# Perceiver layer on one core: one even order for the sampled attention, diagonal context products, rates with stationary weights

## The chip, the cores and the metric

The kernel runs on one NeuronCore of a Trainium2 chip. The metric is the device time of one execution in microseconds (us). Before the change it is 1106.15 us, the median of 3 runs (1105.52 to 1107.12). A core has five engines with queues of their own: TensorE (PE; its weight loads are listed apart, as PEld), VectorE (DVE), ScalarE (ACT), GpSimd (POOL) and SyncE (SP, which here issues transfers). They work at the same time and wait for one another at semaphores.

## The reference

Sixty-four sequences of 32 queries (D = 512, 16 heads of 32) go through a sampled cross attention over 257 context rows, then a chunked recurrent attention with rates, then a mixture of 8 experts. The change touches the first two.

```python
# sampled attention: each query reads 5 positions of the context, by linear interpolation
K = ctx @ Wk.T + bk; V = ctx @ Wv.T + bv; Qp = x @ Wq.T + bq
off = Qp @ Woff.T + boff                        # (B, 32, 16 heads, 5)
loc = mod(ref + off + arange(32), lens)         # ref = -3 .. 1
kg, vg = interp(K, loc), interp(V, loc)         # 5 samples per query and head
w = softmax(sum(Q * kg) * scale)                # over the 5 samples
x1 = x + (sum(w * vg)) @ Wo.T + bo
# recurrent attention, chunks of 16 tokens, on h = layernorm(x1)
lr = softplus(h @ Wlr + 0.001)                  # "rates", (B, L, 16, 2)
q, k, v = short_conv(h @ Wq), short_conv(h @ Wk), short_conv(h @ Wv)
for chunk in chunks: ...                        # softmaxes over q, k; two steps of W_in, W_out
x2 = x1 + o @ Wo
# experts: out = x2 + expert[argmax(gate)](layernorm(x2))
```

## The kernel before, in words

Everything is float32. A float32 matmul shows in the profile as two PE instructions, each with a weight load. The 64 sequences are taken in 8 groups (NG) of 8; a group of the attention is 4 pairs of sequences (PAIRS), numbered j = 0 to 3. A sequence only needs a window of W = 44 of its context rows, since samples lie near the query.

`project_phase` (lines 294 to 563) makes queries and offsets, and the keys and half of the values of group 0. `attend_window_phase` (lines 836 to 1155) is the sampled attention. Each engine has a function `group(t, last)` that lists its work in a fixed order, written out by hand; `n` is the next group and `n.next()` the one after it. There is no planner. Work on later groups is mixed into group t to keep PE fed:

- `values(n, j)`: 4 matmuls of 512 columns (L986) for pair j of the next group; DVE adds the bias and writes V (L909).
- `keys(n.next(), e)`: 4 matmuls of 352 columns (L974) for feature block e of the group after that; ACT writes K (L1074). Keys and values share the two PSUM banks of `ps_kv`, alternating.
- `scores(t, j)`: 32 matmuls with 32 stationary columns and 20 moving ones (L998), into two alternating banks. DVE multiplies them by the tents and reduces (L600 to L604), ACT takes the exponential (L607), DVE normalises (`softmax`, L611 to L613).
- Tents: POOL makes the differences (L589), ACT the absolute value and the ramp (L592, L595).
- Weighting: POOL multiplies tent and weight into `wtent` (L617). DVE `weights(t, j)` sums the five samples: L627 adds the first two slices of `wtent`, both read from SBUF, L629 adds the next ones, L632 writes four row blocks of `A`.
- `turn(t, j)`: PE transposes A (L1006); ACT copies it to `AT` (`turned`, L1107).
- `context(t, j)`: PE multiplies V by AT (L1017) with 8 matmuls of 44 rows, 128 stationary and 128 moving columns, for 2 sequences x 4 feature blocks. A feature block holds 4 heads, and the 128 columns of AT hold the same 4 heads, so only the four 32x32 diagonal blocks of each product are used. ACT picks them out with 4 instructions (L1096) into `cT`, and after pair 3 issues the store of cT to `c_scr` (L1102).

POOL also reorders the raw context of group t+2 (`early.reorder`, L777, a copy of 128x1408) after the difference in iteration j = 1, and spreads its queries (`early.spread`, L784, four copies) in iteration j = 2. A reorder waits until PE has made all values of group t (the buffer's previous user), a spread until all scores of group t are made. On SP, the loads of context and queries follow these two. In the last group the same engines also run the entry of the next phase (`Lead`: y, sums, enter, deviation, entered, turned, copied), in positions given by `if last`. The phase is left when every engine is through its list; ACT's ends with a wait for its stores.

`fast_phase` (lines 1313 to 2110) is the recurrent attention. Projections go through the ring `FRONT` (L643), 18 named fills over 4 PSUM banks in turn: a fill waits until the reader of the fill four names earlier is through. The fill `lr` (L1799) makes the rates with 8 matmuls: the 128x128 blocks of hT are stationary, 32 columns of Wlr move. `group` on PE mixes the fills of the next group into the current one by `go(...)`; on ACT and DVE `ahead(...)` does the same. `experts_phase` follows and is not touched.

The order of one attention group on PE before the change is: turn 0, values(n,0), scores(t,3), scores(n,0), turn 1, context 0, values(n,1), turn 2, context 1, scores(n,1), values(n,2), context 2, values(n,3), turn 3, keys 0 to 2, scores(n,2), keys 3, context 3.

## Time and profile before

| what | us |
|---|---|
| median of 3 runs | 1106.15 |
| profiled execution, its time | 1105.41 |
| its span | 1103.6 |
| PE busy | 991.9 (90%) |
| DVE busy | 715.0 (65%) |
| ACT busy | 436.9 (40%) |
| POOL busy | 253.2 (23%) |
| attention phase, first to last PE work | 127.3 to 406.6 |
| recurrent phase begins on PE | 413.6 |

The span is the stretch from the first to the last profiled instruction of the execution; the execution's time has 1.8 us more around it. Busy shares are means over phases with different limits. In the rows, times count from the span's start; in a timeline an entry merges the like instructions that follow each other, the number behind x says how many, and the idle time before an entry stands in brackets with what ended it. The difference of two start times is what an entry costs its engine; durations of neighbouring PE entries overlap by about 0.1 us.

### The profile page before, as it was taken

To read this page: it belongs to the slowest core of one execution; us is meant where nothing else is said; L and a number is where in the kernel's file an instruction comes from. 1 tells how busy PE (TensorE), PEld (TensorE's weight loads), DVE (VectorE), ACT (ScalarE), POOL (GpSimd) and SP (SyncE) were. 2 spreads that over 40 slices of the span, in tenths; PEclk is the share of its full clock that TensorE was granted. 3 is DMA by queue.
4 is the path that set the end of the run, shared out by engine and by line. 5 is a ranking of instruction groups with operands and counts; after the bars stand their busy time and mean duration, and the time that the engine had idled before them with its cause. 6 is when DMAs were issued, how large, how long until landed. Compare 5 with 4: busy or idle time off the path is not lost. (4 is left out here: it accounts for less than half of the span.)

```text
span 1103.6 us, 24083 instructions
## 1 busy us (share of the span) xinstructions
PE 991.9 (90%) x9852; PEld 697.8 (63%) x9852; DVE 715.0 (65%) x1643; ACT 436.9 (40%) x946; POOL 253.2 (23%) x305
## 2 busy tenths in 40 slices
PE   4999899999999849899999999999999868947997
PEld 4887455555565437586867768586767747744443
DVE  3575477677676846488787878788787858341332
ACT  1221255666756653342534434252434425201110
POOL 0457465565563400000000000000000000013553
PEclk9999999999999969899999999999999878756999
DMA  4374111101101010100101010010100212264441
GB/s 151 115 296 183 48 64 47 52 35 66 67 20 41 39 59 1 39 2 1 59 1 59 1 59 2 14 47 1 59 1 21 87 68 78 77 274 157 156 156 40
DMA packets 27824, 75.68 MB, mean 69 GB/s; under 512 B 4606, under 2 KB 9150, under 8 KB 25664
## 3 DMA queue, kind: packets, MB, share of 16 engines
q1 hardware_dynamic: 20256, 53.12, 13.4%
q0 software_dynamic: 5152, 12.59, 3.5%
q10 hardware_dynamic: 2304, 8.39, 1.9%
q8 instruction: 80, 1.31, 0.5%
q14 instruction: 32, 0.26, 0.1%
HBM read 56.79 MB, written 22.81 MB: 72 GB/s over the span
## 5 line engine op out<-in xcount | busy, mean ns | idle before, releaser
L1096 ACT ACTIVATE aw_cT<-aw_psum_av 32x256 f32<-32x256 f32 x128 | 80.3, 627 | 35.2 <-PE aw_psum_av L1017 34.1
L2293 PE MATMUL ex_psum_y<-ex_We,ex_gT 128*128 x184 | 85.1, 608 | 0.0
L617 POOL TENSOR_TENSOR aw_wtent<-aw_tent,aw_e 128x800 f32<-128x800 f32 x32 | 49.4, 1544 | 115.0 <-DVE aw_e L613 113.5
L1445 POOL COPY fw_x<-fw_x 128x1024 f32<-128x1024 f32 x4 | 4.2, 1039 | 297.3 <-DMA xh_scr<-fw_x 297.3
L1775 PE MATMUL fw_psum_front<-all_even,all_aWq 128*128 128x256 f32 x256 | 63.5, 398 | 7.0 <-PEq L245 7.0
L1775 PE MATMUL fw_psum_front<-all_even,all_aWk 128*128 128x256 f32 x256 | 61.2, 383 | 0.1
L1775 PE MATMUL fw_psum_front<-all_even,all_aWv 128*128 128x256 f32 x256 | 60.6, 385 | 0.0
L986 PE MATMUL ld_psum_kv<-all_xWv,er_c 128*128 128x512 f32 x128 | 59.9, 612 | 0.0
L488 PE MATMUL pj_psum_q<-pj_hT,pj_Wq 128*128 128x256 f32 x256 | 59.1, 391 | 0.0
L1775 PEld LDWEIGHTS fw_psum_front<-all_even,all_aWq 128*128 128x128 f32 x256 | 49.5, 198 | 14.7 <-issue 7.5
L1775 PE MATMUL fw_psum_back<-all_aWo,fw_oT 128*128 128x512 f32 x128 | 57.0, 599 | 0.0
L2255 DVE TENSOR_TENSOR ex_res<-ex_psum_y,ex_xg 128x512 f32<-128x512 f32 x23 | 15.9, 692 | 63.4 <-PE ex_psum_y L2293 63.4
L2293 PEld LDWEIGHTS ex_psum_y<-ex_We,ex_gT 128*128 128x128 f32 x184 | 34.2, 196 | 35.1 <-issue 35.1
L1775 PE MATMUL fw_psum_front<-all_xWo,all_wide 128*128 128x512 f32 x112 | 55.3, 640 | 0.3 <-PEq L245 0.3
L2303 ACT ACTIVATE ex_gT<-ex_psum_t 128x512 f32<-128x512 f32 x23 | 13.7, 597 | 105.0 <-PE ex_psum_t L2279 105.0
L589 POOL TENSOR_TENSOR aw_tent<-all_const,all_ix 128x800 f32<-128x800 f32 x32 | 50.5, 1579 | 17.7 <-issue 15.3
L1566 DVE TENSOR_TENSOR fw_qk<-fw_psum_back,all_const 128x512 f32<-128x512 f32 x64 | 39.8, 684 | 22.8 <-PE fw_psum_back L1822 22.8
L488 PEld LDWEIGHTS pj_psum_q<-pj_hT,pj_Wq 128*128 128x128 f32 x256 | 49.6, 197 | 6.9
L1775 PEld LDWEIGHTS fw_psum_front<-all_even,all_aWk 128*128 128x128 f32 x256 | 47.6, 190 | 7.5 <-issue 1.4
L1775 PEld LDWEIGHTS fw_psum_front<-all_even,all_aWv 128*128 128x128 f32 x256 | 47.6, 190 | 7.5 <-DVE fw_qT L1487 1.4
L2017 ACT ACTIVATE fw_at<-fw_at,fw_atop 128x128 f32<-128x128 f32 x128 | 49.5, 387 | 5.2 <-DVE fw_atop L1587 5.2
L986 PE MATMUL ld_psum_kv<-all_xWv,all_even 128*128 128x512 f32 x112 | 51.5, 603 | 0.0
(292 smaller groups left out, 2136.9 us busy)
## 6 DMA issues: line engine op xcount, KB each, us to landing
ex_We<-expert SPq DMA_DIRECT2D x1, 8192.0 KB, 22.8
er_craw<-ctx SPq DMA_DIRECT2D x8, 704.0 KB, 4.5
pj_x<-x_tok SPq DMA_DIRECT2D x8, 512.0 KB, 3.7
q_scr<-pj_QT ACTq DMA_DIRECT2D x8, 512.0 KB, 3.1
er_Qr<-q_scr SPq DMA_DIRECT2D x8, 512.0 KB, 3.4
c_scr<-aw_cT ACTq DMA_DIRECT2D x8, 512.0 KB, 3.3
all_wide<-c_scr SPq DMA_DIRECT2D x8, 512.0 KB, 5.1
all_wide<-x_lb SPq DMA_DIRECT2D x8, 512.0 KB, 5.7
```

The costliest lines, as they stand in the source:

```text
L488: mm = nc.tensor.matmul(ps_q[:, e, :], Wq[:, c, e * P:(e + 1) * P], hT[t.p][:, c, :], start=(c == 0), stop=(c == KC - 1))
L589: return nc.gpsimd.tensor_tensor(self.tent[r][:], bc(rows, 1, self.nu * NK), bc(ix, 2, self.wr), ALU.subtract)
L617: return eng.tensor_tensor(self.wtent[:], self.tent[r][:], bc(self.e[:].rearrange("p u k -> p (u k)"), 2, self.wr), ALU.mult)
L986: mm = nc.tensor.matmul(ps_kv[:, j % 2, :], rows, Wv[:, c, :], start=(c == 0), stop=(c == KC - 1))
L1096: mm = nc.scalar.activation(cT[t.p][rows].rearrange("p c (q b) -> p b c q", b=BG)[:, 2 * j:2 * j + 2], ps_av[rows, :, :, hq * L:(hq + 1) * ...
L1445: nc.gpsimd.tensor_copy(x2[:], x1[t.p][:]).then_inc(kept.sem, 1)
L1566: nc.vector.tensor_tensor(qk[:, h_], back.bank(n, KC), bc(causal, 1, KC), ALU.mult).then_inc(back.read["dve"].sem, 1)
L1775: last = nc.tensor.matmul(ring.bank(fill)[:, 0:n], lhsT(c), rhs(c), start=(c == 0), stop=(c == KC - 1))
L2017: mm = nc.scalar.activation(at[:, n // KC, n % KC, :], at[:, n // KC, n % KC, :], ACT.Exp, bias=atop[:, n:n + 1], scale=ATT_SCALE, accum_o ...
L2255: nc.vector.tensor_tensor(res[r % 2][:], ps_y[:, r % 2, :], xg[r % 4][:, 0, :], ALU.add).then_inc(res_done.sem, 1)
L2293: mm = nc.tensor.matmul(ps_y[:, r % 2, :], gT[r % 2][:, c, :], We[:, bass.ds(which, 1), c, :].rearrange("p o d -> p (o d)"), start=(c == 0 ...
L2303: nc.scalar.activation(gT[r % 2][:], ps_t[:, r % 2], ACT.Copy).then_inc(t_cp.sem, 1)
```

## The change

The attention's lists are rewritten so that each pair has the same shape. PE: turn j, values(n,j), context j, one set of scores, keys(n.next(), j). Values now always use bank 0 of `ps_kv` and keys always bank 1. The scores are (t,3) for j = 0 and (n, j-1) after that. DVE, ACT and the prologue follow. The reorder of the context on POOL moves from iteration j = 1 to j = 0, behind the difference there, followed by a wait for its own completion; the spread moves from j = 2 to j = 1. The context product takes only the diagonal blocks: 32 matmuls of 44 rows, 32 stationary and 32 moving columns in place of 8, into two alternating halves of the banks, and ACT copies all of it with one instruction; PE may be two pairs ahead of that copy, not one. In the last group, ACT's `deviation` and PE's `lead.turned` stand behind context 3. In the recurrent phase the rates are made in two fills: `lp` holds, for each of the four feature blocks, Wlr stationary (32 columns) against 256 moving columns of hT, each block in its own quarter of the partitions; ACT copies it (`rates_part`), and `lr` sums the quarters and turns them with 2 matmuls against a constant. `lp` stands before `k0` in the ring, which then has 19 names.

```diff
+    c[:, CSUM:CSUM + 2 * H] = (p % (2 * H))[:, None] == np.arange(2 * H)[None, :]
...
-         ("k2", "dve"), ("k0", "dve"), ("lr", "dve"), ("q0", "dve"), ("k1", "dve"), ("v0", "dve"), ("q3", "dve"),
+         ("k2", "dve"), ("lp", "act"), ("k0", "dve"), ("lr", "dve"), ("q0", "dve"), ("k1", "dve"), ("v0", "dve"), ("q3", "dve"),
...
+                    if j == 0 and runs(t, 2):
+                        pool.wait_ge(diff.sem, diff.at(t.r, 3))
+                        early.reorder(pool, t.r + 2)
+                        pool.wait_ge(cw_done.sem, cw_done.at(t.r + 2, 1))
                     if j == 1 and runs(t, 2):
-                        early.reorder(pool, t.r + 2)
-                    if j == 2 and runs(t, 2):
-                        pool.wait_ge(diff.sem, diff.at(t.next().r, 1))
+                        pool.wait_ge(diff.sem, diff.at(t.r, PAIRS))
                         pool.wait_ge(s_ps.sem, s_ps.at(t.r + 1, 0))
                         early.spread(pool, t.r + 2)
...
-            def enter(n):
-                values(n, 1)
-                scores(n, 0)
-                values(n, 2)
...
                 weights(t, 2)
+                if more:
+                    values(n, 1)
                 softmax(t, 3)
                 if more:
-                    enter(n)
+                    scores(n, 0)
                 if last:
                     lead.sums(dve)
                 weights(t, 3)
@@ -949,16 +950,17 @@
                     lead.enter(dve)
                     lead.entered(dve)
                 if more:
+                    values(n, 2)
                     softmax(n, 0)
+                    scores(n, 1)
                     values(n, 3)
-                    scores(n, 1)
 
             first = Round(0, 0)
+            values(first, 2)
             scores(first, 0)
-            values(first, 2)
             softmax(first, 0)
+            scores(first, 1)
             values(first, 3)
-            scores(first, 1)
...
             def keys(t, e):
                 if e == 0:
                     pe.wait_ge(cw_done.sem, cw_done.at(t.r, 1))
-                if e < 2:
-                    pe.wait_ge(v_cp.sem, v_cp.at(t.r - 1, PAIRS - 1 + e))
-                else:
-                    pe.wait_ge(k_cp.sem, k_cp.at(t.r, e - 1))
+                pe.wait_ge(k_cp.sem, k_cp.at(t.r, e))
                 for c in range(KC):
-                    mm = nc.tensor.matmul(ps_kv[:, e % 2, 0:W * BG], Wk[:, c, e * P:(e + 1) * P], cw[t.p][:, c, :, 0:W],
+                    mm = nc.tensor.matmul(ps_kv[:, 1, 0:W * BG], Wk[:, c, e * P:(e + 1) * P], cw[t.p][:, c, :, 0:W],
                                           start=(c == 0), stop=(c == KC - 1))
...
             def values(t, j):
-                if j < 2:
-                    pe.wait_ge(k_cp.sem, k_cp.at(t.r, KC - 1 + j))
-                else:
-                    pe.wait_ge(v_cp.sem, v_cp.at(t.r, j - 1))
+                pe.wait_ge(v_cp.sem, v_cp.at(t.r, j))
                 for c in range(KC):
 
                     rows = cw[t.p][:, c, 2 * j:2 * j + 2, :].rearrange("p b m -> p (b m)")
-                    mm = nc.tensor.matmul(ps_kv[:, j % 2, :], rows, Wv[:, c, :], start=(c == 0), stop=(c == KC - 1))
+                    mm = nc.tensor.matmul(ps_kv[:, 0, :], rows, Wv[:, c, :], start=(c == 0), stop=(c == KC - 1))
...
             def context(t, j):
                 pe.wait_ge(at_cp.sem, at_cp.at(t.r, j + 1))
                 pe.wait_ge(v_cp.sem, v_cp.at(t.r, j + 1))
-                pe.wait_ge(av_cp.sem, av_cp.at(t.r, j))
-                for u in range(U):
-                    b, g = u % 2, u // 2
-                    rows = slice(b * 64, b * 64 + W)
-                    mm = nc.tensor.matmul(ps_av[:, b, g, :], V[t.p][rows, j, g * P:(g + 1) * P], AT[rows, g, :],
-                                          start=True, stop=True)
+                pe.wait_ge(av_cp.sem, av_cp.at(t.r, j - 1))
+                for g in range(KC):
+                    for b in range(2):
+                        rows, to = slice(b * 64, b * 64 + W), (j % 2 * KC + g) * L
+                        for hq in range(HQ):
+                            one = slice(hq * HD, (hq + 1) * HD)
+                            mm = nc.tensor.matmul(ps_av[one, b, to:to + L], V[t.p][rows, j, g * P + hq * HD:g * P + (hq + 1) * HD],
+                                                  AT[rows, g, hq * L:(hq + 1) * L], start=True, stop=True)
                 mm.then_inc(av_ps.sem, 1)
 
             def group(t, last):
-                n, more = t.next(), runs(t, 1)
-                turn(t, 0)
-                if more:
-                    values(n, 0)
-                scores(t, 3)
-                if more:
-                    scores(n, 0)
-                if last:
-                    pe.wait_ge(v_cp.sem, v_cp.at(t.r, PAIRS))
-                    lead.y(pe, 0)
-                turn(t, 1)
-                context(t, 0)
-                if last:
-                    lead.y(pe, 1)
-                if more:
-                    values(n, 1)
-                turn(t, 2)
-                context(t, 1)
-                if more:
-                    scores(n, 1)
-                    values(n, 2)
-                context(t, 2)
-                if more:
-                    values(n, 3)
-                turn(t, 3)
-                if runs(t, 2):
-                    for e in range(KC - 1):
-                        keys(n.next(), e)
-                if more:
-                    scores(n, 2)
-                if runs(t, 2):
-                    keys(n.next(), KC - 1)
-                if last:
-                    lead.turned(pe)
-                context(t, 3)
+                n, more, far = t.next(), runs(t, 1), runs(t, 2)
+                for j in range(PAIRS):
+                    turn(t, j)
+                    if more:
+                        values(n, j)
+                    if last and j == 0:
+                        scores(t, 3)
+                        pe.wait_ge(v_cp.sem, v_cp.at(t.r, PAIRS))
+                        lead.y(pe, 0)
+                    if last and j == 1:
+                        lead.y(pe, 1)
+                    context(t, j)
+                    if last and j == PAIRS - 1:
+                        lead.turned(pe)
+                    if j == 0 and more:
+                        scores(t, 3)
+                    elif more:
+                        scores(n, j - 1)
+                    if far:
+                        keys(n.next(), j)
 
             first, second = Round(0, 0), Round(0, 1)
             scores(first, 0)
             values(first, 2)
             scores(first, 1)
+            keys(second, 0)
             values(first, 3)
-            for e in range(KC - 1):
+            for e in range(1, KC - 1):
                 keys(second, e)
             scores(first, 2)
             keys(second, KC - 1)
...
                     act.wait_ge(c_out[t.p].sem, c_out[t.p].at(t.i, 0))
-                for hq in range(HQ):
-                    rows = slice(hq * HD, (hq + 1) * HD)
-
-                    mm = nc.scalar.activation(
-                        cT[t.p][rows].rearrange("p c (q b) -> p b c q", b=BG)[:, 2 * j:2 * j + 2],
-                        ps_av[rows, :, :, hq * L:(hq + 1) * L], ACT.Copy)
-                mm.then_inc(av_cp.sem, 1)
+                half = slice(j % 2 * KC * L, (j % 2 + 1) * KC * L)
+                nc.scalar.activation(cT[t.p][:].rearrange("p c (q b) -> p b c q", b=BG)[:, 2 * j:2 * j + 2],
+                                     ps_av[:, :, half].rearrange("p b (c q) -> p b c q", c=KC), ACT.Copy).then_inc(av_cp.sem, 1)
...
                 n, more, far = t.next(), runs(t, 1), runs(t, 2)
-                turned(t, 0)
-                weights(t, 2)
-                tents(t, 3)
-                context(t, 0)
-                turned(t, 1)
-                weights(t, 3)
-                if more:
-                    tents(n, 0)
-                context(t, 1)
-                turned(t, 2)
-                if more:
-                    weights(n, 0)
-                    tents(n, 1)
-                context(t, 2)
-                if last:
-                    lead.deviation(act)
-                turned(t, 3)
-                if last:
-                    lead.copied(act)
-                if far:
-                    keys(n.next(), 0)
-                if more:
-                    weights(n, 1)
-                if far:
-                    keys(n.next(), 1)
-                if more:
-                    tents(n, 2)
-                if far:
-                    keys(n.next(), 2)
-                    keys(n.next(), 3)
-                context(t, 3)
+                for j in range(PAIRS):
+                    turned(t, j)
+                    x = t if j < 2 else n
+                    if j < 2 or more:
+                        weights(x, (j + 2) % PAIRS)
+                    x = t if j < 1 else n
+                    if j < 1 or more:
+                        tents(x, (j + 3) % PAIRS)
+                    context(t, j)
+                    if last and j == PAIRS - 1:
+                        lead.deviation(act)
+                        lead.copied(act)
+                    if far:
+                        keys(n.next(), j)
 
...
+                    elif fill == "lp":
+                        pe.wait_ge(*front.free(i, "lp"))
+                        for c in range(KC):
+                            mm = nc.tensor.matmul(front.bank("lp")[c * 2 * H:(c + 1) * 2 * H, 0:GT], Wlr[:, c, :], hT[:, c, :],
+                                                  start=True, stop=True)
+                        mm.then_inc(front.filled.sem, 1)
                     elif fill == "lr":
                         pe.wait_ge(*front.free(i, "lr"))
+                        pe.wait_ge(*front.used(i, "lp"))
                         for part in range(TT):
-                            for c in range(KC):
-                                mm = nc.tensor.matmul(front.bank("lr")[:, part * 2 * H:(part + 1) * 2 * H],
-                                                      hT[:, c, part * P:(part + 1) * P], Wlr[:, c, :],
-                                                      start=(c == 0), stop=(c == KC - 1))
+                            mm = nc.tensor.matmul(front.bank("lr")[:, part * 2 * H:(part + 1) * 2 * H],
+                                                  lp[:, part * P:(part + 1) * P], const[:, CSUM:CSUM + 2 * H], start=True, stop=True)
                         mm.then_inc(front.filled.sem, 1)
...
-                go("k0")
+                go("lp", "k0")
...
+            def rates_part(t):
+                act.wait_ge(*front.full(t.r, "lp"))
+                nc.scalar.activation(lp[:], front.bank("lp")[:, 0:GT], ACT.Copy).then_inc(front.read["act"].sem, 1)
...
-                ahead("k2", "k0", "q0")
+                ahead("k2")
+                if not last:
+                    rates_part(n)
+                ahead("k0", "q0")
```

## Rows read from the trace of the kernel before

**Rows 1.** The page's engine totals (busy us, share of the span, instructions).
```profile
PE 991.9 (90%) x9852; PEld 697.8 (63%) x9852; DVE 715.0 (65%) x1643; ACT 436.9 (40%) x946; POOL 253.2 (23%) x305
```

**Rows 2.** Busy time by windows (window, length, engines with counts, PEclk, DMA share, GB/s).
```profile
146.18:182.38 36.20, 34.66 (x401) 20.55 (x399) 26.16 (x61) 19.70 (x33) 21.67 (x15) 0.95 0.11 36
160.03:165.79 5.76, 5.76 (x74) 2.89 (x73) 1.84 (x4) 4.98 (x8) 3.41 (x3) 0.71 0.29 94
249.85:283.58 33.73, 33.26 (x402) 19.83 (x400) 23.86 (x60) 21.79 (x36) 19.32 (x14) 1.00 0.15 55
351.06:378.49 27.43, 23.72 (x371) 13.90 (x369) 20.90 (x54) 20.04 (x33) 9.37 (x6) 1.00 0.16 60
378.49:413.62 35.13, 20.50 (x168) 13.46 (x169) 19.42 (x50) 19.05 (x32) 6.21 (x4) 0.69 0.17 62
```

**Rows 3.** Timeline of PE in attention group 3 (start, us, entry, idle before).
```profile
249.85 0.66 PE L1006 MATMUL aw_psum_at<-all_const,er_A 128*128 128x128 f32 x4
250.35 3.60 PE L986 MATMUL ld_psum_kv<-all_xWv,all_even 128*128 128x512 f32 x8
253.88 0.74 PE L998 MATMUL aw_psum_s<-aw_K,er_Qb 128*32 128x20 f32 x64
...
255.16 0.66 PE L1006 MATMUL aw_psum_at<-all_const,er_A 128*128 128x128 f32 x4
255.75 1.16 PE L1017 MATMUL aw_psum_av<-aw_AT,aw_V 44*128 44x128 f32 x16
256.84 3.70 PE L986 MATMUL ld_psum_kv<-all_xWv,all_even 128*128 128x512 f32 x8
261.01 0.66 PE L1006 MATMUL aw_psum_at<-all_const,er_A 128*128 128x128 f32 x4 [0.47 <-DVE er_A L632]
```

**Rows 4.** Timeline of PE in a group of the recurrent phase.
```profile
600.46 0.46 PE L1752 MATMUL fw_psum_back<-fw_atT,fw_vt 128*32 128x32 f32 x32
600.74 0.49 PE L1752 MATMUL fw_psum_back<-fw_atT,fw_kt 128*32 128x32 f32 x32
601.15 1.97 PE L1799 MATMUL fw_psum_front<-all_aWlr,all_even 128*128 128x32 f32 x16
602.96 1.97 PE L1775 MATMUL fw_psum_front<-all_even,all_aWq 128*128 128x256 f32 x8
...
609.67 1.08 PE L1842 MATMUL fw_psum_back<-fw_qk,fw_vt 128*32 128x128 f32 x32
...
616.84 0.60 PE L1768 MATMUL fw_psum_back<-all_const,fw_vT 128*128 128x128 f32 x4
```

**Rows 5.** Timeline of POOL and DVE, around a reorder and in group 3.
```profile
146.24 2.76 POOL L777 COPY all_even<-er_craw 128x1408 f32<-128x1408 f32 x1
146.89 2.31 DVE L627 TENSOR_TENSOR aw_psum_small<-aw_wtent 128x160 f32<-128x160 f32 x1 [0.58 <-PE aw_psum_at L1006]
149.96 1.32 DVE L632 TENSOR_TENSOR er_A<-aw_psum_small,aw_wtent 32x160 f32<-32x160 f32 x4
...
267.11 0.69 DVE L909 TENSOR_TENSOR er_V<-ld_psum_kv,all_xbv 128x512 f32<-128x512 f32 x1 [2.45 <-PE ld_psum_kv L986]
267.71 0.32 DVE L627 TENSOR_TENSOR aw_psum_small<-aw_wtent 128x160 f32<-128x160 f32 x1
```

**Rows 6.** Timeline of ACT in the prologue: the copy of a block of keys.
```profile
143.14 0.55 ACT L1074 ACTIVATE aw_K<-ld_psum_kv,all_xbk 128x352 f32<-128x352 f32 x1 [0.15 <-PE ld_psum_kv L974]
```

**Rows 7.** The page's costliest groups (busy, mean ns of one, idle before).
```profile
L1096 ACT ACTIVATE aw_cT<-aw_psum_av 32x256 f32<-32x256 f32 x128 | 80.3, 627 | 35.2 <-PE aw_psum_av L1017 34.1
```

**Rows 8.** Timeline of the last attention group, from its last weights to its end.
```profile
393.87 1.32 DVE L632 TENSOR_TENSOR er_A<-aw_psum_small,aw_wtent 32x160 f32<-32x160 f32 x4
...
399.88 1.28 ACT L174 ACT_TABLE_LOAD   x1
...
404.67 0.60 ACT L736 ACTIVATE all_even<-ld_psum_kv 128x512 f32<-128x512 f32 x1 [0.26 <-PE ld_psum_kv L705]
...
409.23 0.34 ACTq L1102 DMA_DIRECT2D c_scr<-aw_cT  x1
```

15 lines of the change are left out of this document (9 added, 6 removed).

## The prediction

> **What bounds the kernel now.** I read the page's totals first: PE is busy for 90% of the span and no other engine for over 65% [rows 1]. A mean does not say which stage pays, so the attention was cut into windows by its groups next. The reader sees there that groups 1 to 5 take 33.73 us each (one row stands for five alike) with PE busy for 33.26 at full clock, DVE for 23.86 and POOL for 19.32; group 0 takes 36.20, group 6, which makes no keys, 27.43 with PE idle for 3.7, and the last group with the change of phase 35.13 with PE busy for 20.50 [rows 2]. So in groups 0 to 5 time is PE's work plus its stalls, and behind them it is a chain through DVE and ACT. Third came PE's timeline of one group: entries follow without a gap but for one wait of 0.47 us for DVE [rows 3]. The recurrent phase is bound by PE too.
>
> **Context products, 24 pairs of groups 0 to 5.** A context costs 256.84 - 255.75 = 1.09 us, 16 PE instructions [rows 3]. The new one has 64, of 32 stationary and 32 moving columns. The nearest form is L1752, 32 instructions of that size in 0.28 and 0.41 us from start to start [rows 4]. 64 of them take at most 0.84; should the two row halves run beside each other, half of the lower, 0.28. Old contexts hint at this: 16 instructions of 128 columns in 1.09. I take C = 0.55. That many small instructions in a row are issued fast enough: scores, 64 instructions of 20 columns, take (255.16 - 253.88)/2 = 0.64 [rows 3].
>
> The Trainium skill, "TensorE: Matmul & The Clock Gate", section "Wait — 56ns, not 53.3ns?", says that matmuls never start closer together than about 25 ns, however small. By that, C would be 1.6 us, an estimate, and the change a loss at this place; the scores start every 10 ns [rows 3], so the trace disagrees for four column strips used in turn, and I go by the trace.
>
> **The even step.** Without contexts and the wait, a group is 33.73 - 0.47 - 4 x 1.09 = 28.90 us, or 7.22 for each of four even steps [rows 2, 3]. With C a step is 7.78, four are 31.1.
>
> Does DVE keep up? Its work of a group is 23.86 and nothing is added [rows 2]. I went through its list against steps of 7.78: values, two steps apart from their use, and scores fit; weights 1 to 3 are ready 1.5 us or more ahead of their turn. The weights of the next group's pair 0 are not. They stand behind values(n,3), which PE ends at 0.50 + 3.53 + 0.1 = 4.1 us after the last turn's start [rows 3]. The copy takes 0.6 to the next start (267.71 - 267.11), the sums 0.32 and 2.1, so A would be ready at 7.1, ahead of the next turn at 7.78 [rows 5].
>
> **The moved reorder.** It now stands in iteration j = 0 on POOL, whose weighting falls in the group before; there it waits for the same event, the end of values(n,3). So POOL's copy starts at 4.1 and DVE's L627, which reads two operands from SBUF, at 4.7. In group 0 such a pair is seen: the reorder runs from 146.24 to 149.00, L627 begins at 146.89 and ends at 149.20, 2.31 us in place of 0.32 [rows 5]. In groups 1 to 5 the reorder fell where DVE had no L627. The new order makes it meet L627 each time: end of copy 4.1 + 2.76 = 6.9, L627 7.1, sums until 151.28 - 149.20 = 2.08 later, 9.2, turn at 9.3. That step is 9.3 and not 7.78, whatever C is; queued behind L627 on DVE is the whole next pair, and PE waits 1.5 us. A group with it is 3 x 7.78 + 9.3 = 32.6. Reorders exist for groups 2 to 7, and the first is in the prologue, so five groups (0 to 4) end so and group 5 does not. The spread, one iteration earlier, holds POOL's weighting of pair 2 until about 11.5 us, its turn is at 15.6: hidden. SP's loads follow both by most of a group. Left out, this meeting would be worth 5 x 1.5 = 7.5 us.
>
> The Trainium skill, "SBUF — State Buffer", section "Who interferes with whom", states the rule: a DVE instruction with two SBUF inputs contends with a GpSimd instruction that reads SBUF, and the later one blocks fully. The 2.31 us of L627 agree [rows 5]. By the rule the five stalls come; a reader who took only PE's work would leave them out.
>
> Terms: group 0, 36.20 - 32.6 = -3.6 (its stall of about 1.5 and the stretch at clock 0.71 [rows 2] go as well); groups 1 to 4, 4 x (33.73 - 32.6) = -4.5; group 5, 33.73 - 31.1 = -2.6.
>
> **Prologue.** Keys have one bank now, so a fill waits for ACT's copy of the one before, 0.55 [rows 6], and ACT has other work between. Bounds 0 and three such waits, 1.7; I take +0.8.
>
> **Group 6.** No keys, PE idle for 3.7 of 27.43 [rows 2]: DVE's chain sets it. Contexts no longer count. Late next is L627 behind POOL's differences. Bounds 0 and -2.2 (4 x 0.54); I take -1.1.
>
> **Last group and change of phase.** ACT's copy of a context is 4 instructions of 627 ns [rows 7]; one of 256 columns is left, 0.63. Before: DVE's last weights end at 395.19; ACT is in old copies until the table load at 399.88, the normalisation's last copy ends at 405.27, behind it stand context 3, its 2.5 us of copies and the store at 409.23; PE enters the next phase at 413.62 [rows 2, 8]. After: turn, copy, context, copy are over 2.9 us behind 395.19, the store is issued by 398.9, the table load starts there, 1.0 earlier, and the last copy ends at 404.3. The store has its 4.39 us to the next phase (413.62 - 409.23) beside that chain. What of the 4.39 is leaving the phase isn't shown; with all of it the next phase starts at 408.7 (-4.9), with none but the store's own end at 404.8 (-8.8). I take 1.6, nearer to the small end since most of it must be the 512 KB: 405.9, -7.7. DVE's chain to 395.19 is unchanged. The cold clock of the entry stays.
>
> **Rates.** `lr` costs 602.96 - 601.15 = 1.81 us for 16 instructions [rows 4], eight times. `lp` has 8 instructions of 256 moving columns in four strips. L1842, four strips of 128 columns, shows 32 in 1.08, so strips overlap; 8 of 256 are then about 0.5. The new `lr` has 4 with full weights, as the turning of 4 blocks, under 0.60 [rows 4]: 0.5. `k0` must wait for the reader of `q1`, one name later than now, about 0.3. Net 1.81 - 1.3 = 0.5 each, -4.0. Bounds: strips side by side and no wait, -0.9 each; strips one by one, as a fill of 1.97 [rows 4], +0.7 each: -7 to +5.5. ACT's new copy is in its idle time.
>
> **Sum.** +0.8 - 3.6 - 4.5 - 2.6 - 1.1 - 7.7 - 4.0 = -22.7. The profiled execution took 1105.41 us (span 1103.6 and 1.8 around it), so 1082.7; the median of the runs is 0.74 above it: 1083.4, forecast 1083.
>
> **Rivals.**
> 1. *No meeting of reorder and L627*, because DVE gets there first or the context arrives elsewhere: 1083 - 7.5 = 1076. For it: the gap between both starts is only 0.6 us. Against: the 2.31 us row.
> 2. *The clock falls at the five stalls.* In group 0 a stall of about 1.5 us was followed by a stretch at 0.71 of 2.4 GHz, 5.76 us long [rows 2], so some 1.5 us lost. Five of these: 1083 + 7.5 = 1091. Against: the wide fills ahead of and behind the new stalls; in group 0 small products stood behind it.
> 3. *The phase does not end earlier*, since the next cT and x loads or the fetching of code hold it: 1083 + 7 = 1090. Against: those loads are issued ahead of the store.
> 4. *The small products are slow, and the kernel with them.* At L1842's rate, 1.08/32 = 34 ns [rows 4], 64 cost 2.2 us; a step is 9.4, group 5 gets 6.6 longer, five groups 5.0 each: +31.5, 1115. It decides, against all the gains, from C = 1.85 us, 29 ns an instruction, since 0.1 of C costs 1.9 us. At the 25 ns of the Trainium skill's page named above it would be about 1103, an estimate, still faster. Against: L1752 and scores at 9 to 13 ns.
>
> **How the numbers follow.** Forecast 0.62 (own range 1078 to 1089), rival 1 0.12, rival 2 0.11, rival 3 0.10, rival 4 with other losses 0.05. The range 1074 to 1093 holds the first four with the rates' bounds near them and leaves rival 4 out. A difference under 0.2%, 2.2 us, can't be told from none here. Only rival 4 is slower; the others lie 13 us or more below before. Faster 0.94, same 0.02, slower 0.04.
>
> **What would show it.** Right: contexts of 0.4 to 0.7 us; PE gaps of about 1.5 us ahead of turn 0 in groups 1 to 5, with L627 near 2.4 us beside L777; groups near 32.6, 31.1 and 26.3; one copy of 0.63 per context; a store issued over 5 us before the phase ends; `lp` with `lr` near 1.0. Wrong: a context above 0.84, no gap at turn 0, new gaps at other turns, clock below 1.00 in groups 1 to 5, or a next phase that starts over 6 us behind ACT's last copy.

## The result, and the profile after

The changed kernel takes 1086.95 us (median of 4 runs, 1086.34 to 1088.54), the kernel before 1105.91 beside it: a ratio of 0.9833, 95% interval 0.9821 to 0.9845, 19 us faster. The forecast was 1083, its range 1074 to 1093. The profiled execution took 1086.34 with a span of 1084.6, 19.0 under the span before. Each cut of the profile below answers to one shown of before.

First the page's engine totals of the kernel after, against [rows 1].

```profile
PE 967.7 (89%) x11356; PEld 673.8 (62%) x11356; DVE 732.1 (68%) x1643; ACT 380.1 (35%) x858; POOL 254.4 (23%) x305
```

PE issues 1504 instructions more and is busy for 24 us less; ACT lost 57 us, DVE gained 17. DVE issues the same 1643 instructions, so its 17 us are time in which something held it. The windows of the attention say where, against [rows 2]: group 0, group 3, group 5, group 6, and the last one with the change of phase.

```profile
147.74:180.44 32.70, 31.35 (x593) 18.41 (x592) 25.05 (x57) 14.87 (x25) 18.34 (x13) 1.00 0.12 39
245.97:278.75 32.78, 31.41 (x593) 18.46 (x593) 26.99 (x61) 14.43 (x24) 19.55 (x13) 1.00 0.16 56
311.51:342.75 31.24, 31.24 (x592) 18.59 (x593) 25.38 (x64) 13.87 (x23) 16.77 (x12) 1.00 0.05 19
342.75:370.03 27.28, 22.55 (x561) 12.48 (x559) 25.14 (x59) 12.81 (x21) 12.49 (x8) 1.00 0.13 42
370.03:397.79 27.76, 15.82 (x361) 9.77 (x361) 19.40 (x50) 9.68 (x16) 6.21 (x4) 0.79 0.22 79
```

Group 5, in which no reorder runs, is PE's work without a gap, 31.24 of 31.24. Group 3 has 1.4 us of PE idle, at full clock. Group 6 hardly moved. PE's timeline at the end of group 4 shows the idle time, against [rows 3]:

```profile
302.19 0.60 PE L1002 MATMUL aw_psum_at<-all_const,er_A 128*128 128x128 f32 x4
302.63 3.60 PE L982 MATMUL ld_psum_kv<-all_xWv,er_c 128*128 128x512 f32 x8
306.16 0.76 PE L1015 MATMUL aw_psum_av<-aw_AT,er_V 44*32 44x32 f32 x64
306.84 0.74 PE L994 MATMUL aw_psum_s<-aw_K,er_Qb 128*32 128x20 f32 x64
307.52 2.63 PE L973 MATMUL ld_psum_kv<-all_even,all_xWk 128*128 128x352 f32 x8
311.51 0.66 PE L1002 MATMUL aw_psum_at<-all_const,er_A 128*128 128x128 f32 x4 [1.36 <-DVE er_A L634]
```

A context is 306.84 - 306.16 = 0.68 us from start to start, where the old one was 1.09. The turn at 311.51 waits 1.36 us for DVE's last weights; the same wait stands ahead of turn 0 of each of groups 1 to 5. What DVE and POOL did meanwhile, against [rows 5]:

```profile
306.39 2.76 POOL L779 COPY er_c<-er_craw 128x1408 f32<-128x1408 f32 x1 [1.89 <-PE ld_psum_kv L982]
...
306.26 0.69 DVE L913 TENSOR_TENSOR aw_V<-ld_psum_kv,all_xbv 128x512 f32<-128x512 f32 x1 [2.78 <-PE ld_psum_kv L982]
306.87 2.49 DVE L629 TENSOR_TENSOR aw_psum_small<-aw_wtent 128x160 f32<-128x160 f32 x1
309.40 0.70 DVE L631 TENSOR_TENSOR aw_psum_small<-aw_psum_small,aw_wtent 128x160 f32<-128x160 f32 x2
310.13 1.32 DVE L634 TENSOR_TENSOR er_A<-aw_psum_small,aw_wtent 32x160 f32<-32x160 f32 x4
```

One event, the end of the values' products, releases POOL's reorder and, through a copy of 0.6 us, the first sum of the weights (L629, L627 of before). The sum starts 0.48 us behind the reorder and ends 0.21 behind its end: 2.49 us in place of 0.32.

ACT's timeline of the last group, against [rows 7, 8]: one copy of 0.63 in place of four, and the store and the table load 19 and 9 us earlier.

```profile
389.51 0.63 ACT L1078 ACTIVATE aw_cT<-aw_psum_av 128x256 f32<-128x256 f32 x1 [0.99 <-PE aw_psum_av L1015]
390.17 0.34 ACTq L1082 DMA_DIRECT2D c_scr<-aw_cT  x1
390.54 1.28 ACT L176 ACT_TABLE_LOAD   x1 [0.40 <-ACT aw_cT L1078]
...
395.34 0.60 ACT L738 ACTIVATE all_even<-ld_psum_kv 128x512 f32<-128x512 f32 x1 [0.26 <-PE ld_psum_kv L707]
...
397.79 1.19 PE L1738 MATMUL fw_psum_front<-all_even,all_aWq 128*128 128x256 f32 x2 [2.48 <-PEq L247]
```

And the rates in a recurrent group, against [rows 4]:

```profile
519.82 0.64 PE L1761 MATMUL fw_psum_front<-all_even,all_aWlr 128*32 128x256 f32 x8
520.60 2.00 PE L1738 MATMUL fw_psum_front<-all_even,all_aWk 128*128 128x256 f32 x8
...
523.22 0.63 PE L1768 MATMUL fw_psum_front<-all_const,fw_lp 128*128 128x32 f32 x4
523.68 1.11 PE L1738 MATMUL fw_psum_front<-all_even,all_aWq 128*128 128x256 f32 x4
```

`lp` takes 0.78 from start to start, with a short wait of the fill behind it, `lr` 0.46: 1.24 in place of 1.81. Between the starts of two stages of a recurrent group it came to 61.44 for 61.82.

### The profile page after: what moved, and what is told of

Same layout as the page of the kernel before. It is cut to its first block and busy times, and to the rows that moved or that the text cites. A ratio compares the mean times of both kernels' runs of the same rounds, so it can differ in the third digit from the quotient of the medians.

```text
span 1084.6 us, 27017 instructions
## 1 busy us (share of the span) xinstructions
PE 967.7 (89%) x11356; PEld 673.8 (62%) x11356; DVE 732.1 (68%) x1643; ACT 380.1 (35%) x858; POOL 254.4 (23%) x305
## 5 line engine op out<-in xcount | busy, mean ns | idle before, releaser
L1450 DVE SCALAR_TENSOR_TENSOR fw_vT<-fw_psum_front,all_conv,fw_vT 128x248 f32<-128x248 f32 (+2 forms) x96 | 44.8, 467 | 9.2 <-ACT fw_vT L1964 7.0
```

Of the source, the lines that this page charges most:

```text
L1450: tap = nc.vector.scalar_tensor_tensor(y[:, s_ * BG:], front.bank(fill)[:, 0:GT - s_ * BG], conv[:, n, b, 3 - s_:4 - s_], y[:, s_ * BG:], ...
```

## The experiments

Products are counted as the trace counts them, two for each of the code (a context is 32 in the code and x64 in the rows, a fill of values 4 and x8). Ratios are to the kernel before, which ran beside each. The changed kernel was run once more on the chip of a later set.

**The changed kernel again.**

> The changed kernel itself, beside the others of this set, since it was first timed on another chip: 1086 to 1088 us by every theory. If it comes out lower, part of what the kernels with a wait seemed to gain was the chip.

1087.0 us (5 runs), 0.9815 [0.9795, 0.9835]: the reference for what follows. Its trace also tells what a single profile can't carry. The same code starts its first turn at 149.57 and not 147.74, and needs 229.80 us and not 231.58 from the start of the last recurrent group to the end; one recurrent group has 62.19 and not 61.44. Windows of the last stretch, the changed kernel first, then the same one again:

```profile
853.02:1084.60 231.58, 182.17 (x1192) 0.80 0.37 130
```

```profile
855.70:1085.50 229.80, 181.16 (x1192) 0.80 0.37 131
```

Differences of 2 us outside the attention's groups are therefore no finding of one trace, while the groups of the attention repeat within 0.1 us.

**Reorder behind the weights' last sum.**

```diff
                         pool.wait_ge(diff.sem, diff.at(t.r, 3))
+                        pool.wait_ge(A_done.sem, A_done.at(t.r, 1))
                         early.reorder(pool, t.r + 2)
```

> The changed kernel, but POOL's reorder of the context also waits until DVE has finished the weights of pair 0 (L634). Theory (the reorder blocks DVE's L629, and by that PE): L629 ahead of turn 0 falls from about 2.5 us to 0.32, the five gaps of 1.35 us at turn 0 go, groups 0 to 4 take 31.2 us like group 5 instead of 32.7, and the time is 5 x 1.5 = 7.5 us under the changed kernel's 1087, so 1079.5. Rival (pair 0 is late by DVE's own list, whatever POOL does): groups stay at 32.7 and the time at 1087. Second rival (the later reorder delays POOL's next weighting or the keys): gaps appear at turn 1 or ahead of the keys, and the time is 1083 to 1088.

1081.72 us, 0.9755 [0.9734, 0.9775]. All of groups 0 to 5 take 31.18, and no wait stands ahead of turn 0. From first turn to next phase it is 242.17 us for the changed kernel's 250.05; the medians show 5.2 of these 7.9, and in this profile the prologue is 2.5 us longer (first turn at 150.21). The row is group 3:

```profile
243.76:274.94 31.18, 31.18 (x593) 18.53 (x592) 24.00 (x62) 14.06 (x24) 19.69 (x14) 1.00 0.17 59
```

DVE is busy for 24.00 and not 26.99: the time that held it is gone with 1.6 us a group.

**Reorder behind the first sum only.**

```diff
                         pool.wait_ge(diff.sem, diff.at(t.r, 3))
+                        pool.wait_ge(alink.sem, alink.at(t.r * PAIRS, 1))
                         early.reorder(pool, t.r + 2)
```

> The changed kernel, but the reorder waits only for the first sum of pair 0's weights (L629, two SBUF operands), and so runs beside L631 and L634 (one SBUF operand, one PSUM). If only an instruction with two SBUF operands is blocked: L631 stays at 0.33 each, L634 at 0.33 each, no gap at turn 0, time 1079.5 as with the reorder behind all of the weights. If POOL's copy blocks any DVE instruction that reads SBUF: L631 or L634 grow by up to 2.7 us, the gaps at turn 0 come back, time about 1087.

1080.76 us, 0.9744 [0.9721, 0.9767]; groups of 31.18 again. DVE and POOL in its timeline:

```profile
302.09 0.32 DVE L629 TENSOR_TENSOR aw_psum_small<-aw_wtent 128x160 f32<-128x160 f32 x1
302.45 0.70 DVE L631 TENSOR_TENSOR aw_psum_small<-aw_psum_small,aw_wtent 128x160 f32<-128x160 f32 x2
302.54 2.73 POOL L779 COPY er_c<-er_craw 128x1408 f32<-128x1408 f32 x1 [2.80 <-DVE aw_psum_small L629]
303.18 1.32 DVE L634 TENSOR_TENSOR er_A<-aw_psum_small,aw_wtent 32x160 f32<-32x160 f32 x4
```

L631 and L634, with one operand in PSUM and one in SBUF, run beside the reorder in the times they have alone (0.70 and 1.32 in both fences). Only L629, with two operands in SBUF, is held. The Trainium skill, "SBUF — State Buffer", section "Who interferes with whom", says that a DVE instruction with at most one SBUF input, outside the two-port modes, does not contend with GpSimd; these rows agree.

**The reorder one pair later**, in iteration j = 1, and the spread in j = 2, as before the change; the waits that the change had put around the reorder go too.

```diff
-                    if j == 0 and runs(t, 2):
...
                     if j == 1 and runs(t, 2):
+                        early.reorder(pool, t.r + 2)
+                    if j == 2 and runs(t, 2):
+                        pool.wait_ge(diff.sem, diff.at(t.next().r, 1))
```

> Edit: the changed kernel with the reorder of the queries put back behind the first pair's differences of the pair after (j = 1) and the spread behind it, everything else as changed. Theory 1 (the stall is the meeting of the reorder with a first sum of two SBUF operands): the gap of 1.36 us ahead of the first turn of groups 1 to 5 goes there and a gap of similar size, up to 1.4 us, comes behind the first pair, since the reorder then lies over that pair's sum or over the next one's; groups stay at 32.2 to 33.0 and the time at 1084 to 1088. Rival (the place in the changed kernel is the only one that meets): groups fall to 31.2 as in the two kernels with a wait, 1080 to 1081. Rival 2: the spread comes too late for the next group's first keys and PE waits for it at their product, 1 to 2 us a group on top: 1089 to 1095.

1081.78 us, 0.9764 [0.9747, 0.9781]. The gap did go to the step behind the first pair, and groups 1 to 5 take 32.17, but its cause is not the meeting that I named. PE's wait in the trace is for data:

```profile
184.79 2.88 POOL L779 COPY er_c<-er_craw 128x1408 f32<-128x1408 f32 x1
...
187.73 2.63 PE L971 MATMUL ld_psum_kv<-er_c,all_xWk 128*128 128x352 f32 x8 [0.90 <-POOL er_c L779]
```

The first keys of the group read what the reorder writes, and it ends at 187.67. So the early place has a reason, 1.0 us a group, and it is a worse place only by its meeting with L629. From first turn to next phase the changed kernel takes 250.05 us, this one 247.09; by the medians of few runs it gains more, 5 us (four runs, 1079.99 to 1084.35, of which the profile is the longest), which its attention does not explain.

**All of POOL's reads behind the first sum.**

```diff
                     ip.weigh(nc.gpsimd, j % 2).then_inc(wp_done.sem, 1)
+                    pool.wait_ge(alink.sem, alink.at(t.r * PAIRS + j, 1))
```

> Edit: on GpSimd one wait for VectorE's first sum of the pair (L629, 0.32 us alone) right after each weighting, so that both the differences and the reorder of the queries stand behind that sum in every pair. Theory 1 (GpSimd's work with two SBUF operands blocks VectorE's sum with two SBUF operands and nothing else): group 6, where the differences at 344.59, 351.59 and 358.58 still meet L629 (1.29 to 1.30 us each instead of 0.32), loses about 3 x 0.5 = 1.5 us, the last group up to 1 us, and groups 0 to 5 stay at 31.18: 1078.5 us, 1 to 2.5 us below the kernel in which only the reorder waits (1080.8). Rival: in group 6 the chain behind the sum (two multiplies and the four reductions) sets the pace and the differences, later now, make the next pair's operand late: same as 1080.8 or 1 us above it.

1079.05 us, 0.9749 [0.9732, 0.9765]. Group 6 takes 25.75 and not 27.28, as expected; the last group 28.47 and not 27.76, which was not.

**The same, but not in the last group.**

```diff
+                    if not last:
+                        pool.wait_ge(alink.sem, alink.at(t.r * PAIRS + j, 1))
```

> Edit: GpSimd's wait for the first sum of each pair as before, but not in the last group, where nothing of the next group is prepared. With the wait everywhere, group 6 took 25.75 us against 27.34 with the reorder's wait alone, and the last group 28.47 against 27.73. Theory 1 (the wait itself delays the last group's weighting or differences by the 0.74 us): the last group returns to 27.7 and the median falls by 0.7 us to about 1078.3. Rival (the last group is longer because group 6 is shorter, and its chain is behind by a fixed place in time): the last group stays at 28.5, 1079.

1080.75 us (1076.6 to 1082.24), 0.9755 [0.9739, 0.9772], in the set in which the changed kernel took 1087.0. Two windows of its attention, group 6 and the last:

```profile
334.82:360.59 25.77, 22.59 (x562) 12.50 (x560) 22.61 (x59) 13.53 (x23) 12.52 (x8) 1.00 0.18 64
360.59:388.45 27.86, 15.82 (x361) 9.76 (x361) 19.40 (x50) 9.68 (x16) 6.22 (x4) 0.78 0.22 79
```

The last group is back at 27.86: the wait itself had cost 0.6 there. From first turn to next phase this takes 240.74 us, the changed kernel in the same set 250.10. The medians show 6.3 of these 9.4; the runs of this kernel spread over 5.6 us. This version and the one above can't be told apart by their times; both beat the changed kernel and the kernel before.

**The context alone**, in the order of before, with the one copy.

```diff
-                pe.wait_ge(av_cp.sem, av_cp.at(t.r, j))
-                for u in range(U):
...
+                pe.wait_ge(av_cp.sem, av_cp.at(t.r, j - 1))
+                for g in range(KC):
+                    for b in range(2):
...
```

> The kernel before with the diagonal context products and the single ACT copy alone (old order, old rates). Theory (PE's work bounds groups 0 to 5): a context costs 0.69 us instead of 1.09; the wait for DVE at turn 2 takes back the saving of context 0 (0.47 grows to 0.9), so groups take 33.73 - 1.2 = 32.5 us; the last group gains about 4.4 us since ACT's copies are short. Sum 6 x 1.2 + 4.4 = 11.6, time 1094.3. Rival (the even order is what lets the smaller products count): groups stay above 33.4, time above 1100.

1102.52 us, 0.9965 [0.994, 0.9991]: 8 us above what I expected. PE's timeline has something that neither kernel shows in its attention:

```profile
161.94 0.76 PE L1019 MATMUL aw_psum_av<-aw_AT,er_V 44*32 44x32 f32 x64
162.62 0.66 PE L998 MATMUL aw_psum_s<-aw_K,er_Qb 128*32 128x20 f32 x54
164.97 0.34 PE L998 MATMUL aw_psum_s<-aw_K,er_Qb 128*32 128x20 f32 x10 [1.69 <-issue]
165.24 5.31 PE L986 MATMUL ld_psum_kv<-all_xWv,er_c 128*128 128x512 f32 x8
```

In the middle of a set of scores PE stands for 1.69 us with no releaser, and the fill behind it takes 5.31 and not 3.60, at a granted clock of 0.69. Five such waits of 1.4 to 2.1 us fall in this attention. The one shown comes behind 118 small products in a row. The other four stand in or right behind context 0, where the old order has two sets of scores, a turn and a context: 192 small products of which the last are reached 2.2 us behind the first.

```profile
222.81 0.74 PE L998 MATMUL aw_psum_s<-er_K,all_wide 128*32 128x20 f32 x64
223.44 0.73 PE L998 MATMUL aw_psum_s<-aw_K,er_Qb 128*32 128x20 f32 x64
224.10 0.66 PE L1006 MATMUL aw_psum_at<-all_const,er_A 128*128 128x128 f32 x4
224.69 0.32 PE L1019 MATMUL aw_psum_av<-aw_AT,er_V 44*32 44x32 f32 x22
226.44 0.56 PE L1019 MATMUL aw_psum_av<-aw_AT,er_V 44*32 44x32 f32 x42 [1.42 <-issue]
```

The changed kernel has as many small products in a group, 128 in each even step, and not one such wait.

**The order alone**, with the context and the rates of before.

```diff
-                for g in range(KC):
-                    for b in range(2):
...
+                for u in range(U):
+                    b, g = u % 2, u // 2
...
-            base(FIRST, *CONV[:4])
-            rates_part(FIRST)
```

> The changed kernel with the old full context products, the four ACT copies and the old rates, so only the order is new. Theory: a step is 7.22 + 1.09 = 8.31 us, the last step of groups 0 to 4 is 9.3 because of the reorder, so these groups take 34.2 (0.5 more than before), group 5 takes 33.2, group 0 still gains 2.0, the prologue loses 1.5, the last group gains 4.7: together 4 us faster, 1102. Rival (the order brings most of the change's gain): under 1095. Rival (long copies on ACT now delay the chain): over 1106.

1103.7 us (10 runs), 0.9965 [0.9951, 0.998]. Groups 1 to 4 take 33.97 for 33.73: the even step is 8.20, and the stall ahead of turn 0 is 0.95. Each half of the change gains some 4 us and all of it 19. The stretch from first turn to next phase shows how the halves help each other. Before it is 267.44 us. The context gains 7.4 in the old order (260.03) and 11.1 in the even one (261.22 to 250.08, the kernel without new rates). In groups 0 to 6 that is 1.6 against 7.2, since the 8.2 us of waits without a releaser come in the old order alone; in the last group, where one copy of a context stands for four, it is 5.8 (35.13 to 29.33) against 3.9 (31.67 to 27.76).

**Without the new rates.**

```diff
-                            mm = nc.tensor.matmul(front.bank("lr")[:, part * 2 * H:(part + 1) * 2 * H],
-                                                  lp[:, part * P:(part + 1) * P], const[:, CSUM:CSUM + 2 * H], start=True, stop=True)
+                            for c in range(KC):
+                                mm = nc.tensor.matmul(front.bank("lr")[:, part * 2 * H:(part + 1) * 2 * H],
+                                                      hT[:, c, part * P:(part + 1) * P], Wlr[:, c, :],
```

> Edit: the changed kernel with the rates made as before (16 products with the hidden states stationary, no copy by ScalarE). The rates part was priced at 0.5 us in each of eight groups, and the traces show 61.43 against 61.81 us for a recurrent group, 0.38 each. Theory 1: the median rises by 8 x 0.38 to 8 x 0.5, 3.0 to 4.0 us, to 1090 to 1091. Rival A (the end of the recurrent phase, 2.4 us longer in the changed kernel than before, is the price of the new wait for the copy): the last group and experts fall from 231.6 to about 229.2 and the median stays at 1087 to 1088. Rival B (the end part hangs on the clock and not on the rates): it stays within 1 us of 231.6.

1089.84 us, 0.9861 [0.9836, 0.9885], 2.9 above the changed kernel. That interval overlaps the changed kernel's first one (to 0.9845) and not its second (to 0.9835), so the times alone are close to noise; but its undisturbed recurrent groups take 61.81, so 0.38 each is confirmed. It also shows a group of 63.83 at a clock of 0.97, as the kernel before does (63.85), and an end part of 229.42. The other traces say a little more. All four kernels with the old rates have one or two groups of 63.5 to 64.0 us, and of the seven traces with the new ones and no added products, one has (63.14). The end part is 227.9 to 230.2 us with the old rates; with the new ones it is 231.3 to 231.9 in five of the seven and 229.7 to 229.8 in two. So both go with the rates more often than not. By what cause is not shown.

**What a small product costs.** Behind each context 64 products that move 8 columns, then 64 of 32 columns in one row half. They write the same values into the same places once more. One run, 1221.25 us.

```diff
+                            mm = nc.tensor.matmul(ps_av[one, b, to:to + 8], V[t.p][rows, j, g * P + hq * HD:g * P + (hq + 1) * HD],
+                                                  AT[rows, g, hq * L:hq * L + 8], start=True, stop=True)
...
+                for again in range(2):
+                    for g in range(KC):
+                        rows, to = slice(0, W), (j % 2 * KC + g) * L
```

> Edit: the changed kernel with, behind each context's 64 products, 64 that move 8 columns instead of 32 into the same places (same row halves and column strips) and 64 of 32 columns that all stand in row half 0 (8 x 4 strips, twice). They overwrite parts of the result with products of the same data, so the output is not the reference's. It measures what the 0.69 us of 64 products consists of. Theory 1 (a price per instruction, about 10.7 ns, whatever the columns): both blocks take about 0.69 us. Theory 2 (the columns per strip set it): the 8-column block takes 0.3 to 0.45 us, and the one-half block 0.69 to 1.1 us. Besides: with some 200 small products in a row, the waits for no releaser of 1.4 to 2.1 us on PE that the kernel with the context alone shows should come in most pairs if they are PE's supply of instructions running out; if they had another cause they stay away.

```profile
310.00 0.72 PE L1015 MATMUL aw_psum_av<-aw_AT,aw_V 44*32 44x32 f32 x62
...
310.57 0.67 PE L1022 MATMUL aw_psum_av<-aw_AT,aw_V 44*32 44x8 f32 x60
...
311.10 0.73 PE L1029 MATMUL aw_psum_av<-aw_AT,aw_V 44*32 44x32 f32 x62
311.76 0.24 PE L994 MATMUL aw_psum_s<-aw_K,er_Qb 128*32 128x20 f32 x5
314.09 1.05 PE L994 MATMUL aw_psum_s<-aw_K,er_Qb 128*32 128x20 f32 x59 [2.09 <-issue]
```

The context takes about 0.55 us up to products of its own kind, the 8-column block 0.52, the one-half block 0.67. Neither theory holds as put. A quarter of the columns saves 6%, so the price is per instruction, 8 to 9 ns over two row halves and four strips, but the second row half matters too: without it 10.5 ns. And the context of 0.68 in the changed kernel has about 0.13 at its end, where the scores behind it use all rows. The long waits came as well: 14 at scores and 12 at contexts, 2.1 us each on average.

**Each context twice.** Both start from the kernel with all of POOL's reads behind the first sum. In `bunched` both blocks stand behind the values. In `spread_out` the first was to stand in the middle of the values. One run each, 1126.21 and 1133.03 us.

```diff
+                for again in range(2):
+                    for g in range(KC):
```

> Edit: the kernel with the first sum's wait, and each context's 64 products issued twice in a row (the same products into the same places), so that 192 small products stand in a row with the scores. Theory 1 (PE's supply of instructions runs dry when too many short ones stand in a row): besides 0.55 to 0.69 us a pair, waits of 1.4 to 2.4 us that no releaser ends come at the small products, at least one in two pairs: groups of 38 us or more instead of 31.19 + 4 x 0.69 = 33.9. Theory 2 (such waits come from the number of instructions over a whole group, or from the queues of DMA): they come here and in the spread kernel alike. Theory 3 (they belong to the order of the kernel before): none come, groups of 33.4 to 34.0.

```diff
+                    if c == 3 and again is not None:
+                        again()
```

> Edit: as the kernel with each context issued twice, but the first of the two blocks stands between the fourth and the fifth of the eight products that make the pair's values, 1.8 us earlier; the number of instructions is the same in groups 0 to 6. Theory 1 (short instructions in a row): no wait without a releaser, or few; groups at 31.19 + 4 x 0.55 to 0.8 = 33.4 to 34.4 us. Theory 2 (the number over a group): as many as in the bunched kernel, groups of 38 us or more.

The second edit missed its place. Values are four products in the code, and x8 in the trace only since each is two there; behind c == 3 is behind the last. Its timeline shows the two blocks in one entry of 128, with the scores at once behind:

```profile
199.10 1.35 PE L1018 MATMUL aw_psum_av<-aw_AT,aw_V 44*32 44x32 f32 x128
200.39 0.40 PE L997 MATMUL aw_psum_s<-er_K,all_wide 128*32 128x20 f32 x25
202.62 0.53 PE L997 MATMUL aw_psum_s<-er_K,all_wide 128*32 128x20 f32 x39 [1.83 <-issue]
```

So it repeats the bunched kernel and says nothing on theory 2: whether such products must stand in a row, or only be many in some microseconds, stays open. What both kernels do show is that the waits come in the even order too (theory 3 falls) once 192 small products stand in a row: nine of 1.5 to 2.4 us at the scores in each, groups 0 to 5 of 35.2 to 40.5 us in the bunched kernel. Its own rows:

```profile
201.39 0.51 PE L995 MATMUL aw_psum_s<-er_K,all_wide 128*32 128x20 f32 x36 [2.00 <-issue]
...
228.79 0.51 PE L995 MATMUL aw_psum_s<-er_K,all_wide 128*32 128x20 f32 x37 [2.21 <-issue]
```

The x count is what is left of the 64: the wait comes each third pair, one product earlier each time. Three pairs of 212 products less one are 635, with their weight loads 1270 instructions. The profile also counts packets (transfers) of instructions, here in the changed kernel (queue, packets, MB, share):

```profile
q8 instruction: 92, 1.51, 0.6%
```

These are 92 packets of 16.4 KB. PE has 23327 instructions in that trace, its semaphore instructions counted too, or 91.1 times 256. In all fourteen traces the packets are as many as PE's instructions divided by 256 and rounded up: 80 before the change, 108 in the bunched kernel, 124 in the probe. Counted so, each of the nine waits at the scores of the bunched kernel is 1280 instructions behind the one before it, five blocks of 256 exactly. The four kernels in which PE waits for no releaser (the context alone, the probe and these two) have 69 such waits, down to 0.2 us. All 69 stand at the same place of a block of 256, and ahead of each a packet of instructions had landed 1.2 to 1.6 us before PE went on, 2.2 to 3.1 us behind the packet's start. A block of small products alone passes in 1.3 us. So PE stands at the border of a block and waits for its next instructions.

What sets the start of a packet isn't shown. In the changed kernel one block passes in 1.45 us without a wait, the last packet ahead of it having started 5.0 us earlier; the wait behind 118 small products in the kernel with the context alone had a packet that started only 2.4 us before PE went on. So the number of small products in a row is a guide and not the whole rule.

The Trainium skill, "Runtime: NRT & Kernel Launch", section "Instruction fetch mechanics", says that an engine's instructions are fetched in blocks of 16 KiB, 256 instructions, while earlier ones run; the packets and the 69 places agree. The section also calls the crossing of a block mostly hidden. That holds for the changed kernel, which has no such wait, and not for the context alone, where five of 1.4 to 2.1 us cost 8.2 us.

## Why the prediction was right, and where it was not

Right in sign and range, 4 us low; two pairs of errors cancel in it. By its own steps, from the two profiles (before to after):

- *The meeting of reorder and L627*, the step that decided the shape, held in every part: five stalls of 1.36 (1.5 forecast), the sum 2.49 long (2.4), the step with it 213.21 - 203.89 = 9.32 (9.3). Two kernels that only make the reorder wait lose all five. That is rival 1's time brought about by a wait: 1081 to 1082, against the 1076 given for it.
- *Even steps*: 7.80 (7.78). This is two errors that cancel, by luck: a context is 0.68 and not 0.55, and the rest of a step 7.12 and not 7.22 (a turn takes 0.44 to the next start and not 0.50, the last fill a little less). C was right for the products themselves (0.55 in the probe); the term lacked their end ahead of products that use all rows.
- *Groups*: group 0 -3.50 (-3.6), groups 1 to 4 -3.87 (-4.5), group 5 -2.50 (-2.6). The step of 9.3 came out, but three others of 7.80 to 7.85 make 32.77 a group, not 32.6.
- *Group 6*: -0.15 (-1.1), a miss. The bound of 4 x 0.54 was PE's saving on the contexts, 1.09 - 0.55. I named the wait of L627 behind the differences and gave it no price. Each pair runs scores, weighting, L629 and weights one behind the other on DVE and POOL, and POOL starts the differences as soon as its weighting ends, 0.48 ahead of L629, so L629 takes 1.29 in place of 0.32. In the kernel before, one of this group's sums was held (1.00 us, the first view below); now three are. The kernel in which POOL waits for it gets 1.53 back. The rule that I had applied to the reorder I did not apply to the shorter instruction.

```profile
359.06 1.00 DVE L627 TENSOR_TENSOR aw_psum_small<-aw_wtent 128x160 f32<-128x160 f32 x1
```

```profile
344.59 1.58 POOL L591 TENSOR_TENSOR aw_tent<-all_const,all_ix 128x800 f32<-128x800 f32 x1
...
345.07 1.29 DVE L629 TENSOR_TENSOR aw_psum_small<-aw_wtent 128x160 f32<-128x160 f32 x1
```

- *Last group*: -7.37 (-7.7). From ACT's last copy to the next phase 397.79 - 395.94 = 1.85 went by (1.6 taken). Rival 3 is out.
- *Prologue*: +1.56 (+0.8). But the changed kernel's own two profiles differ by 1.8 here, and the kernel with the context alone, whose prologue is the old one, starts its first turn at 149.91 and not 146.18, so neither figure can be called right.
- *Rates*: -0.74 at the entry, -0.53 and six times -0.38: -3.55 (-4.0). `lp` and `lr` were put at 1.0 plus 0.3 of wait and took 1.24; between stages 0.38 of 0.57 arrived. The kernel without them is 2.9 slower by the medians.
- *Not in the sum*: one recurrent group of 63.85 with the clock at 0.97 in the profile of before is gone, -2.04, and the end part is 2.42 longer. The second profile of the changed kernel has an end part of 229.80. As said of the kernel without the new rates, both go with the rates in most traces; the sum had neither, and that they nearly cancel is luck.
- *Rival 2*, the clock: no group from 0 to 5 is below 1.00. The stalls have wide fills on both sides. That this is the reason isn't shown: in the kernel with the context alone two of the five waits were followed by wide fills at 0.69 and 0.68, and three, of 1.4 to 2.1 us and among small products too, by stretches at 1.00.
- *Rival 4*, small products at 34 ns: 10.6 ns were measured. The Trainium skill, "TensorE: Matmul & The Clock Gate", section "Wait — 56ns, not 53.3ns?", gives about 25 ns as the least between starts; over four column strips in turn this trace has 10.6 for each record, 21 for each product of the code, below it either way, and the measurement decides. What I missed was its other form: that many small instructions in a row are "issued fast enough" is true of 128 in each step of 7.8 us, and false of 192 in 2.2. In this change the even order covers it.

The sum was -22.7, the profile gave -19.0. The 3.7 between them: 0.8 in the prologue, 0.8 in groups 0 to 5, 0.95 in group 6, 0.3 in the last group, 0.45 in the rates, 0.4 net in the two stretches at another clock.

## What to carry to other kernels

When a step is moved, look for the event that releases it, and ask which two-operand instruction of another engine the same event releases: here that gave five stalls of 1.36 us, and one wait that cost nothing else took them away. Apply such a rule to every pair of instructions that meet, the short ones too; the same collision with the 1.58 us differences kept nearly all of group 6's gain. And small products, cheap one by one, are a debt on the supply of instructions: a block of 256 instructions that holds nothing else passes in 1.3 us, while PE went on 2.2 us or more behind the start of the packet it waited for. Place them evenly, and look in the trace for waits of PE without a releaser.

## What was not expected of the hardware

- 64 products of 32 x 32 over two row halves and four column strips take 0.55 us among themselves, 8.6 ns each, and 0.68 ahead of products that use all rows; with 8 columns 0.52, with one row half 0.67.
- PE's supply of instructions can run dry: waits of up to 2.4 us, the long ones in or right behind small products, mostly at 192 of them in a row, one at 118, and none at 128 in each step of 7.8. All 69 stand at the border of a block of 256 instructions.
- DVE's sum with two SBUF operands takes 2.49 or 1.29 us in place of 0.32 beside POOL's copy or difference; its sums with one operand in PSUM take the same 0.70 and 1.32 beside it.
